# Constants and loads moved into the first sort's stage, and combining joined with projection

## The diff under test

The stage of constants is gone; its GpSimd, VectorE and SyncE work stands at the head of the stage that sorts. The loads there come in the order edges, weights, x. VectorE takes the statistics of x after the edges have been counted by bucket (`meanwhile(0)`), no longer ahead of the keys. TensorE sums the counts ahead of the first tile, projects 10 tiles (before: 12) ahead of the first turn, and 3 or 2 after every odd one. Combining and the second projection are one stage: statistics are taken for each group of five tiles, the bias is added by TensorE from three bf16 rows, ScalarE copies Q, K and V out of PSUM, and VectorE only splits Q. Four buffers hold projected tiles in place of two. `norm_of_stats` and `norm_scalar` take a range of tiles.

```diff
-def stage_constants(nc, c, sem, x, edges):
...
 def stage_sort_and_project(...):
-    FIRST = 12
+    FIRST = 10
+    BETWEEN = {1: 3, 3: 3, 5: 2, 7: 2, 9: 2, 11: 2, 13: 2}
...
             def _(sp):
+                sp.wait_ge(blank, 3)
+                for tile, a in zip(c.edges, edges):
+                    sp.dma_start(tile[0:EL, :], a.rearrange("(p e) -> p e", p=EL)).then_inc(edges_in, 16)
                 for k, a in enumerate((Wq, Wk, Wv)):
...
                 sp.dma_start(rel_in[0:NREL, :], rel).then_inc(loaded, 16)
+                sp.dma_start(c.x[:, 0:NT - 1, :],
+                             x[0:(NT - 1) * P, :].rearrange("(t p) d -> p t d", p=P)).then_inc(x_in, 16)
+                sp.wait_ge(x_blank, 1)
+                sp.dma_start(c.x[0:LAST, NT - 1, :], x[(NT - 1) * P:N, :]).then_inc(x_in, 16)
...
             def _(dve):
-                norm_vector(nc, dve, c, norm, c.x)
-                st = sort_vector(nc, dve, c, s, b, dst_i, src_i, typ_i, lambda point: None)
+                nc.vector.memset(c.x[:, NT - 1:TB, :], 0.0).then_inc(x_blank, 1)
+                dve.wait_ge(pooled, 8)
...
+                def meanwhile(point):
+                    if point == 0:
+                        dve.wait_ge(x_in, 32)
+                        norm_vector(nc, dve, c, norm, c.x)
+
+                dve.wait_ge(made, 1)
+                dve.wait_ge(edges_in, 48)
+                st = sort_vector(nc, dve, c, s, b, dst_i, src_i, typ_i, meanwhile)
...
-                turned(0)
                 pe.wait_ge(bias_ready, 2)
                 pe.wait_ge(bias_rows_in, 48)
-                project(0)
                 sort_counts_tensor(nc, pe, c, s, b)
-                for t in range(1, FIRST):
+                turned(0)
+                for t in range(FIRST):
                     project(t)
                 tile = FIRST
                 for m in range(SORT_TURNS):
                     sort_turn_tensor(nc, pe, c, s, b, m, sort_source(b, m))
-                    if m % 2:
-                        for t in range(tile, min(TB, tile + 2)):
-                            project(t)
-                        tile += 2
+                    for t in range(tile, tile + BETWEEN.get(m, 0)):
+                        project(t)
+                    tile += BETWEEN.get(m, 0)
...
-def stage_project(nc, c, sem, weights, dram):
...
-def stage_combine(nc, c, sem, dram):
+def stage_combine_and_project(nc, c, sem, dram, weights):
+    KEPT = 4
...
+                def q_parts(t):
+                    u = t % KEPT
+                    dve.wait_ge(copied, t + 1)
+                    ps = Steps(dve, parts, 2 * t)
+                    ps.link(nc.vector.tensor_tensor(rest[:, t % 2, :], qkv[:, u, 0:D], c.q[:, t, 0, :], ALU.subtract))
+                    ps.link(nc.vector.tensor_copy(c.q[:, t, 1, :], rest[:, t % 2, :]))
+                    nc.vector.tensor_tensor(c.q[:, t, 2, :], rest[:, t % 2, :], c.q[:, t, 1, :],
+                                            ALU.subtract).then_inc(split, 1)
+
+                combine(0)
+                normalise(0)
+                combine(1)
+                normalise(1)
+                q_parts(0)
+                q_parts(1)
+                combine(2)
+                q_parts(2)
+                q_parts(3)
+                normalise(2)
+                combine(3)
+                for t in range(4, 7):
+                    q_parts(t)
+                normalise(3)
+                combine(4)
+                normalise(4)
+                for t in range(7, TB):
+                    q_parts(t)
...
+                def projected(t):
+                    u, v = t % 2, t % KEPT
+                    act.wait_ge(qkv_psum, t + 1)
+                    if t >= KEPT:
+                        act.wait_ge(stored[v], t // KEPT * 16)
+                        act.wait_ge(split, t - KEPT + 1)
+                    nc.scalar.activation(qkv[:, v, 0:D], pQK[u][:, 0:D], ACT.Copy, scale=scale)
+                    nc.scalar.activation(c.q[:, t, 0, :], pQK[u][:, 0:D], ACT.Copy, scale=scale)
+                    nc.scalar.activation(qkv[:, v, D:2 * D], pQK[u][:, D:], ACT.Copy)
+                    nc.scalar.activation(qkv[:, v, 2 * D:], pV[u][:, :], ACT.Copy).then_inc(copied, 1)
+
+                weigh(0)
+                weigh(1)
+                norm_scalar(nc, act, norms[0], c, *groups[0])
+                normalised(0)
+                normalised(1)
+                transposed(0)
+                for t in range(TB):
+                    normalised(t + 2)
+                    transposed(t + 1)
+                    projected(t)
+                    for after, g in ((1, 2), (3, 3), (6, 4)):
+                        if t == after:
+                            weigh(g)
+                    for after, g in ((0, 1), (3, 2), (6, 3), (10, 4)):
+                        if t == after:
+                            norm_scalar(nc, act, norms[g], c, *groups[g])
...
+                    for out, lo, hi in ((pQK[u][:, :], 0, 2 * D), (pV[u][:, :], 2 * D, 3 * D)):
+                        nc.tensor.matmul(out, one_rows[:, :], bias_rows[:, lo:hi], start=True, stop=False)
+                        for k in range(C2):
+                            last = nc.tensor.matmul(out, hT[u][:, k, :], w[:, k, lo:hi], start=False, stop=k == C2 - 1)
+                    last.then_inc(qkv_psum, 1)
```

More of the change, by code:

```diff
@@ L176, in norm_vector, with norm_of_stats, norm_scalar @@
     norm_of_stats(nc, dve, c, norm)
[L179 to L186, removed]
+def norm_of_stats(nc, dve, c, norm, lo=0, hi=TB):
+    n, at = hi - lo, slice(lo, hi)
+    dve.wait_ge(norm.stats, n)
+    st = Steps(dve, norm.stats, n)
+    mean_e, m2_e, mean_o, m2_o = (c.stats[:, at, k] for k in (1, 2, 4, 5))
+    st(nc.vector.tensor_tensor(c.norm[:, 0, at], mean_e, mean_o, ALU.add))
+    st(nc.vector.tensor_tensor(c.norm[:, 1, at], mean_e, mean_o, ALU.subtract))
+    st(nc.vector.tensor_tensor(c.norm[:, 2, at], m2_e, m2_o, ALU.add))
     st.sync()
-    st.link(nc.vector.tensor_tensor(c.norm[:, 1, :], c.norm[:, 1, :], c.norm[:, 1, :], ALU.mult))
-    st.link(nc.vector.scalar_tensor_tensor(c.norm[:, 2, :], c.norm[:, 1, :], D / 4.0, c.norm[:, 2, :],
+    st.link(nc.vector.tensor_tensor(c.norm[:, 1, at], c.norm[:, 1, at], c.norm[:, 1, at], ALU.mult))
+    st.link(nc.vector.scalar_tensor_tensor(c.norm[:, 2, at], c.norm[:, 1, at], D / 4.0, c.norm[:, 2, at],
                                            ALU.mult, ALU.add))
-    nc.vector.tensor_scalar(c.norm[:, 3, :], c.norm[:, 2, :], 1.0 / D, 1e-5, ALU.mult, ALU.add).then_inc(norm.var, 1)
+    nc.vector.tensor_scalar(c.norm[:, 3, at], c.norm[:, 2, at], 1.0 / D, 1e-5, ALU.mult, ALU.add).then_inc(norm.var, 1)
     dve.wait_ge(norm.std, 1)
-    st.link(nc.vector.reciprocal(c.rstd[:, :], c.norm[:, 1, :]))
-    nc.vector.scalar_tensor_tensor(c.shift[:, :], c.norm[:, 0, :], -0.5, c.rstd[:, :], ALU.mult,
+    st.link(nc.vector.reciprocal(c.rstd[:, at], c.norm[:, 1, at]))
+    nc.vector.scalar_tensor_tensor(c.shift[:, at], c.norm[:, 0, at], -0.5, c.rstd[:, at], ALU.mult,
                                    ALU.mult).then_inc(norm.ready, 1)
-def norm_scalar(nc, act, norm, c):
+def norm_scalar(nc, act, norm, c, lo=0, hi=TB):
     act.wait_ge(norm.var, 1)
-    nc.scalar.activation(c.norm[:, 1, :], c.norm[:, 3, :], ACT.Sqrt).then_inc(norm.std, 1)
+    nc.scalar.activation(c.norm[:, 1, lo:hi], c.norm[:, 3, lo:hi], ACT.Sqrt).then_inc(norm.std, 1)
 class SortSemaphores:
@@ L524, in sorted_fields, with stage_sort_and_project @@
     st.sync()
-def stage_sort_and_project(nc, c, sem, weights, dram):
+def stage_sort_and_project(nc, c, sem, x, edges, weights, dram):
     T = "L0_"
-    FIRST = 12
+    FIRST = 10
+    BETWEEN = {1: 3, 3: 3, 5: 2, 7: 2, 9: 2, 11: 2, 13: 2}
+    assert FIRST + sum(BETWEEN.values()) == TB
     scale = float(D // HA) ** -0.5
@@ L576, in stage_sort_and_project @@
         dst_i, src_i, typ_i = c.edges
+        made = sem(T + "constants_made")
+        pooled = sem(T + "constants_pool")
+        summed = sem(T + "constants_summed")
+        blank = sem(T + "edges_blank")
+        edges_in = sem(T + "edges_loaded")
+        x_blank = sem(T + "x_blank")
+        x_in = sem(T + "x_loaded")
         with nc.Block() as block:
@@ L603, in _ @@
             def _(pool):
+                st = Steps(pool, pooled)
+                for a in c.edges:
+                    nc.gpsimd.memset(a[96:P, :], 0).then_inc(blank, 1)
+                pool.wait_ge(blank, 3)
+                st(nc.gpsimd.memset(c.ident[:, :], 0.0))
+                st(nc.gpsimd.iota(c.place_i[:, :], pattern=[[P, 2]], base=0, channel_multiplier=1))
+                st(nc.gpsimd.iota(c.bucket_i[:, :], pattern=[[1, NB]], base=1, channel_multiplier=0))
+                st(nc.gpsimd.memset(c.ones[:, :], 1.0))
+                st(nc.gpsimd.memset(c.upto[:, :], 1.0))
+                st(nc.gpsimd.memset(c.zero[:, :], 0.0))
```

(181 more changed lines are left out.)

125 lines of the change are left out of this document (removed).

## The program it belongs to

```python
edge_index = jnp.stack([src, dst])
x = x + _L0_gnn_ref(_layernorm(x), edge_index, edge_type_64, ...)   # Q, K, V of x, softmax over edges
x = x + _L0_ffn_ref(_layernorm(x)[None], ...)[0]                    # one of 8 experts for each node
x = x + _L1_gnn_ref(_layernorm(x), Wq, bq, Wk, bk, Wv, bv, Wo, bo, src, dst)
x = x + _L1_ffn_ref(_layernorm(x)[None], ...)[0]

def _L0_ffn_ref(...):                                   # its end
    y_tok = ybuf[idx, pos_g] * (prb * kept)[:, None]
    return jnp.nan_to_num(y_tok.reshape(B, L, D), nan=0.0, posinf=10000.0, neginf=-10000.0)

def _L1_gnn_ref(h, ...):                                # its beginning
    q = (h @ Wq + bq).reshape(n, HD, HEADS) * scaling
    k = (h @ Wk + bk).reshape(n, HD, HEADS)
    v = (h @ Wv + bv).reshape(n, HD, HEADS)
```

## The kernel as it stood

| what | us |
|---|---|
| median of the timed runs | 2362.95 |
| the profiled execution's own time | 2367.44 |
| its span | 2365.6 |
| VectorE busy in the span | 1809.9 (77%) |
| TensorE busy in the span | 1691.1 (71%) |
| VectorE busy between 0 and 27 us | 2.58 |
| first store of projected rows issued, first projection | 55.81 |
| VectorE starts combining | 1358.92 |
| VectorE takes the first tile of the second projection | 1428.68 |
| GpSimd's wait for the second attention, from 1387.81 | 115.6 |

### Profiler output for the unedited kernel

How to read it: one execution, slowest core, us unless ns; L and a number is a source line. 1 busy time by engine, 2 the same in 40 slices (tenths; PEclk the granted TensorE clock), 3 DMA queues, 4 the chain that set the end, 5 groups by cost and what they waited for, 6 DMA issues and landing times. The chain is left out here.

```text
span 2365.6 us, 36785 instructions
## 1 busy us (share of the span) xinstructions
PE 1691.1 (71%) x8687; PEld 1138.2 (48%) x8687; DVE 1809.9 (77%) x3765; ACT 1407.5 (59%) x5157; POOL 1005.2 (42%) x1068
## 2 busy tenths in 40 slices
PE   2874687877877767755999709677777777766198
PEld 0432455655555544353665505355555555544166
DVE  5977899999999976684542087799999999966731
ACT  1321499999999984241222113189999999982231
POOL 1322776767667620012000130477777777720012
PEclk9887799999999888557999959789999999988599
DMA  2101887888878751131333122577777777750031
GB/s 83 49 36 38 268 242 238 229 237 238 227 230 234 225 100 63 61 116 52 112 111 116 33 60 76 181 223 228 219 222 224 224 223 222 214 87 15 33 126 38
DMA packets 157865, 351.97 MB, mean 149 GB/s; under 512 B 32182, under 2 KB 67485, under 8 KB 157671
## 3 DMA queue, kind: packets, MB, share of 16 engines
q0 software_dynamic: 74048, 240.50, 34.8%
q1 hardware_dynamic: 83622, 109.22, 15.5%
HBM read 315.66 MB, written 33.95 MB: 148 GB/s over the span
## 5 line engine op out<-in xcount | busy, mean ns | idle before, releaser
L991 POOL DMA_INDIRECT L_att_ring<-kv_table,other_node x880 | 863.0, 981 | 471.2 <-issue 257.0
L1302 ACT ACTIVATE L_att_ring<-L_att_ring 128x64 f32<-128x64 f32 (+1 forms) x3520 | 803.3, 320 | 0.1
L1383 PE MATMUL L_att_pA<-L_att_ring,L_att_oh 128*128 128x260 f32 (+1 forms) x1760 | 499.8, 430 | 121.1 <-DVE L_att_ring L1150 61.3
L1383 PEld LDWEIGHTS L_att_pA<-L_att_ring,L_att_oh 128*128 128x128 f32 x1760 | 351.1, 213 | 220.0 <-issue 166.9
L1345 PE MATMUL L_att_pQ<-q_place,L_att_ohT 128*128 x2640 | 398.6, 295 | 52.9 <-issue 32.0
L1345 PEld LDWEIGHTS L_att_pQ<-q_place,L_att_ohT 128*128 128x128 bf16 x2640 | 251.2, 104 | 176.6 <-issue 115.1
L1057 DVE TENSOR_TENSOR L_att_ring<-L_att_pQ,L_att_ring 128x1024 f32<-128x1024 f32 x220 | 267.5, 1216 | 24.5 <-DMA L_att_ring<-kv_table,other_node 15.6
L1066 DVE TENSOR_REDUCE L_att_s<-L_att_ring 128x16 f32<-128x1024 f32 (+1 forms) x220 | 266.0, 1209 | 0.4
L1164 DVE TENSOR_TENSOR sums<-L_att_pA,sums 128x260 f32 (+1 forms) x440 | 185.9, 422 | 65.2 <-PE L_att_pA L1383 32.7
L1288 ACT ACTIVATE L_att_oh<-iota,low_of_node 128x128 f32<-128x128 f32 x664 | 209.6, 386 | 0.0
L2053 POOL DMA_INDIRECT combine_y<-expert_out,place x25 | 29.9, 1197 | 274.3 <-PEq L2048 267.0
(11 more groups left out here) (444 smaller groups left out, 2531.4 us busy)
## 6 DMA issues: line engine op xcount, KB each, us to landing
L_att_rows<-low_of_edge SPq DMA_DIRECT2D x112, 256.0 KB
moe_w<-in_L_ffn_w SPq DMA_DIRECT2D x16, 1024.0 KB, 8.6
L_att_rows<-type_of_edge SPq DMA_DIRECT2D x56, 256.0 KB
L_att_ring<-kv_table,other_node POOLq DMA_INDIRECT x880
kv_table<-L_qkv SPq DMA_DIRECT2D x52, 256.0 KB, 2.0
L_att_starts<-segment_starts SPq DMA_DIRECT2D x336, 4.0 KB
expert_in<-moe_zeros SPq DMA_DIRECT2D x8, 512.0 KB
moe_x<-expert_in SPq DMA_DIRECT2D x8, 512.0 KB, 8.9
```

What stands on the lines that cost most here:

```text
L991: nc.gpsimd.indirect_dma_start(out=ring[:, sl % RING, 0:2 * D], out_offset=None, in_=dram.kv, in_offset=bass.IndirectOffsetOnAxis(ap=c.oth ...
L1302: last = nc.scalar.activation(v, v, ACT.Copy, scale=ring[:, i, 2 * D + h:2 * D + h + 1])
L1383: last = nc.tensor.matmul(pA[gp % 2][:, :], oh[j][:, i, :], ring[:, gq % RQ * QUAD + i, D:2 * D + H], start=i % 2 == 0, stop=i % 2 == 1)
```

## A guess before measuring

Both changed stretches were taken to be bound by VectorE. From 2362.95 us, 15 us for the first stretch and 26 us for the second were subtracted, giving 2322 us, range 2308 to 2338.

## Timing with the edit

The edit saved 0.54% of the run time.

The changed kernel takes 2349.74 us (median of 4 runs, 2345.86 to 2350.72) against 2362.84 us before: ratio 0.9946, 95% interval 0.993 to 0.9962. It is 13.1 us faster; 41 us had been forecast. The profiled executions (spans 2365.6 and 2347.2 us) differ by 18.4 us, as that of the kernel before took 2367.44 us, 4.6 us over its median.

| stretch | before | after | difference |
|---|---|---|---|
| start to the first attention's first load of rows | 234.11 | 226.23 | -7.9 |
| first attention | 665.73 | 664.92 | -0.8 |
| output of the first GNN | 93.28 | 92.07 | -1.2 |
| experts, to the first gather of the combining | 357.46 | 362.70 | +5.2 |
| first gather of the combining to that of the second attention | 152.81 | 139.70 | -13.1 |

What follows compares the result with a forecast made beforehand.

Steps and rivals of the forecast that it cites:

- the first stage: Start through the sort: sort 17 us earlier, less 2 us for waits for turns; gain 15 us.
- the joined one: Combining with the second projection: end near 1477 us in place of near 1503; gain 26 us.
- What paces the second projection: Second projection: VectorE at 2.8 us a tile before; afterwards ScalarE's copies, 2.7 us with waits, 41 us for 15 tiles.
- The order on VectorE: Combining with second projection: splittings from tile 7 wait for the last combining, about 1431 us; four buffers hold ScalarE at tile 10.
- The start of the sort: First stretch: keys need the edges alone and start near 8 us, not 39.89; the sort moves forward about 17 us.
- The waits for turns: Sort in the first stretch: projection starts some 4 us later, turns earlier; TensorE stood 31.5 us, so only 2 us lost.
- The stages between: Attention stages and the experts, between the two changed stretches: neither should notice the change.

## Review

### Why the prediction was wrong

The direction held; the size did not: 41 us were forecast, 15 in the first stage and 26 in the joined one, and 13.1 came. The main cause of the shortfall is the bias that moved to TensorE in the joined stage: without its bias matmuls a tile took 2.81 us in place of 3.72, the joined stage 119.0 us in place of 139.7, and the kernel 2334.13 us, ratio 0.9869 in place of 0.9946.

- **What paces the second projection.** The forecast put the old pace of 2.8 us a tile down to VectorE and the new one, 2.7 us, to ScalarE's copies, and it put the bias matmuls on TensorE at nothing. This step failed. TensorE was busy 25.00 of 25 us in the old projection at the full granted clock, VectorE 21.14; and with the bias matmuls left out a tile took the same 2.8 us in the joined stage, where VectorE was busy only 5.95 of 15 us. So TensorE set both paces: taking the bias and Q's first copy off VectorE could not shorten a tile, and the bf16 bias rows lengthened it by 0.9 us. ScalarE's six instructions of a tile took 1.97 us, not 2.5, and then it waited 1.76 us for TensorE. The first projection of the old kernel, which had such rows, already ran at 3.72 us a tile (transposes at 68.05 and 71.77 us). The joined stage still gained 13.1 us, since projecting began while combining ran: VectorE took the first projected tile 31 us behind the first gather (1377.05 against 1345.92) in place of 78 (1428.68 against 1350.58).
- **The order on VectorE.** The forecast saw ScalarE held at tile 10 by four full buffers until VectorE was through the last combining at about 1431 us, which is 80.4 us behind the first gather of the old kernel. VectorE was through 80.6 us behind the first gather (1426.5 against 1345.92), but that this fits is luck: ScalarE was never held there, it came to tile 10 at TensorE's pace, and VectorE waited 5.15 us for a square root that stood behind tile 10 on ScalarE. What the order cost lies earlier. ScalarE's program has the square root of a later group ahead of the normalising of tiles 6 and 9, so it waited for VectorE's statistics, and TensorE stood 5.52 and 2.15 us. In the seven microseconds behind each pause TensorE's granted clock was 0.57 and 0.51, and a tile took 6.4 and 6.8 us in place of 3.72. With the first tile, which met the low clock too, this makes, as an estimate from these rows, most of the 17 us by which TensorE's 113.8 us of projecting (1366.70 to 1480.45) exceed 26 tiles of 3.72. Without the bias rows the stage shortened by 20.7 us under the same order.
- **The start of the sort.** Forecast as 17 us earlier, it came 13.85 us earlier (46.52 in place of 60.37 us). The edges landed later than estimated, so the keys began at 10.6 and not at 8 us; and VectorE waited 4.5 us for the counts in place of 0.8, because TensorE's program has the bias rows' arrival ahead of them. These two losses, 2.6 and 3.7 us, would have left less than 11 us. Some 3.2 came back that the forecast did not have: the three last steps that make the keys took 1.71 us in place of 4.88. Before, GpSimd worked on the bias beside them (40.97 to 45.63 us), afterwards it did not; that this slowed them was not tried.
- **The waits for turns.** 2 us were taken back for them, for a projection that starts 4 us later against earlier turns; 6.2 came, though the first projected rows were stored only 0.6 us later (56.38 against 55.81). The 31.5 us for which TensorE stood lay ahead of turns that have no tiles ahead of them. Ahead of the others it had stood 9.2 us in all, 7.6 of them before the very first turn. That room was given up, and a third tile of 3.72 us was put twice where VectorE left none. With 12 tiles ahead of the first turn and two at each place the waits fell by 6.7 us, the sort's rows were stored at 206.86 in place of 213.28 us, and the ratio to the kernel before fell from 0.9946 to 0.9912, which is 8 us and more than the trace shows.
- **The stages between.** They were to notice nothing. The experts' stage lost 5.2 us, for a loop of VectorE over the statistics of x took 0.70 us a turn in place of 0.49. Eleven tiny instructions put ahead of it brought back 12.76 us for the 26 turns (18.2 after the change); the stretch from the stage's first load to its first scatter fell from 62.9 to 57.9 us. With the new first stage alone the kernel took 0.999 of the time before.

Of the terms, -7.9 (first stage), +5.2 (experts) and -13.1 (joined stage) make -15.8 us, and the medians say -13.1. The rest is within what one kernel's executions differ by: ten runs of the kernel with the new first stage alone spread from 2360.01 to 2366.48 us.

### What to carry to other kernels

Before work is moved off an engine, look whether that engine sets the pace: busy shares of a steady stretch show it (25.00 of 25 us against 21.14), a wait of 0.33 us ahead of an instruction does too. Price work that moves to an engine from the same work elsewhere in the trace, together with what it does to its neighbours, and count idle time only at the place where the new work will stand. After a change, compare the untouched stages too.

### What was not expected of the hardware

Two bf16 matmuls with 3 rows of bias cost TensorE 0.91 us of a tile at full granted clock (3.72 us with them, 2.81 without), 0.52 in themselves and 0.39 in the f32 matmuls and transposes around them. Why the neighbours take longer was not tried.

A loop of one VectorE instruction per turn took 0.49 or 0.70 us a turn, with nothing changed but the instructions ahead of it. It was slow in all four traces that have the same VectorE program up to it (the change, and the kernels without bias rows, with two tiles per turn, and with the first stage alone), and fast in the kernel before and with eleven instructions ahead of it. The same loop in the first stage ran its 26 turns in 12.73 us in the execution in which it was slow here, so it was not the state of the chip. The Trainium skill, "Runtime: NRT & Kernel Launch", section "Instruction fetch mechanics", says that instructions come in blocks of 256, and that a taken branch whose target lies outside the two blocks at hand has to wait for a transfer. The trace does not show a transfer for each turn: the profile's two instruction queues moved 80 and 115 packets before, 82 and 116 after the change, 82 and 116 again with the loop moved and fast, and 80 and 114 with the first stage alone, where it was slow. What about the place makes the loop slow is left open.
